# Sixteen more zero-tile products behind the context's landing, ahead of the key products

## The edit

`keep_warm` gets an option: with it, TensorE waits for the context's landing before the products. It is called a second time with 16 products behind the 42, ahead of the first key product. The products are the same (128x128 zeros in bf16, into `ps_d`).

```diff
-            def keep_warm(n):
+            def keep_warm(n, context=False):
 
                 pe.wait_ge(w_nought, 1)
+                if context:
+                    pe.wait_ge(l_c, 16)
                 for _ in range(n):
                     mm(ps_d[:, 0:P], nought[:], nought[:], start=True, stop=True)
 
-            keep_warm(42); keys(0); keys(1); keys(2); turn_x(0); values(0); values(1); queries(0); keys(3)
+            keep_warm(42); keep_warm(16, context=True); keys(0); keys(1); keys(2); turn_x(0); values(0); values(1); queries(0); keys(3)
```

## What the kernel has to compute

```python
x = x + tanh(g_xattn) * attention(layernorm(x), context, context)   # q = x@Wq+bq, k = c@Wk+bk, v = c@Wv+bv, softmax, @Wo+bo
h = layernorm(x)
shared = (silu(h @ shared_gate) * (h @ shared_up)) @ shared_down
probs = softmax(h @ router)          # the two largest of 8 are kept as coefficients
routed = sum_e coef_e * (silu(h @ gate_e) * (h @ up_e)) @ down_e
x = x + tanh(g_ffn) * (routed + shared)
```

## Where the time went without the edit

| | |
|---|---|
| time, median of 3 executions | 177.84 us (176.7 to 177.88) |
| span of the profiled execution, slowest core (core 3) | 175.6 us |
| spans of cores 0 to 7 | 173.6, 172.0, 173.9, 175.6, 173.6, 172.1, 173.9, 173.2 us |
| mean granted clock of cores 0 to 7 | 0.99, 1.00, 0.99, 1.00, 0.99, 1.00, 0.99, 0.99 |
| granted clock, cores 0, 2, 4, 6 and 7, from 8 to 10 us | 0.50 |
| granted clock, cores 1, 3 and 5, 0 to 16 us | 1.00 |
| TensorE busy | 163.1 us, 93% of the span |
| issue of the context's load | 1.73 us from the start |
| wait ahead of the key products, cores 1, 3 and 0 | 1.83, 2.04 and 2.94 us |

### Profiler output for the unedited kernel

How to read it: one execution, slowest core, us unless ns; L and a number is a source line. 1 busy time by engine, 2 the same in 40 slices (tenths; PEclk the granted TensorE clock), 3 DMA queues, 4 the chain that set the end, 5 groups by cost and what they waited for, 6 DMA issues and landing times.

```text
span 175.6 us, 3693 instructions; the slowest of 8 cores (172.0 to 175.6 us)
## 1 busy us (share of the span) xinstructions
PE 163.1 (93%) x1238; PEld 153.6 (87%) x1238; DVE 97.0 (55%) x298; ACT 99.9 (57%) x298; POOL 110.8 (63%) x142
## 2 busy tenths in 40 slices
PE   7598788877999999999999999999999999999993
PEld 7466478756898998999999999999999999999993
DVE  2044868958559288258458527266646462364342
ACT  2235999998936397686565674943317425333440
POOL 8528254999994239997760984343617857688550
PEclk9999999999999999999999999999999999999999
DMA  5996117800000240000250100000061100710001
GB/s 91 252 296 232 40 33 231 301 36 0 0 4 0 49 196 2 6 2 0 32 213 0 60 0 4 2 0 4 2 241 30 33 0 2 243 52 7 4 0 60
DMA packets 6109, 12.11 MB, mean 69 GB/s; under 512 B 709, under 2 KB 3916, under 8 KB 5580
## 3 DMA queue, kind: packets, MB, share of 16 engines
q1 hardware_dynamic: 6092, 11.89, 21.5%
HBM read 10.47 MB, written 1.08 MB: 66 GB/s over the span
## 4 chain that ended last, share of the span: by engine, by line
PE 71%; ACT 8%; DMA 8%; DVE 7%; issue 3%; SPq 1%; POOL 0%; DVEq 0%; ACTq 0%; POOLq 0%
PE ps_gu L466 30%; PE ps_d L490 13%; PE ps_c L397 7%; ACT pr L585 4%; DMA ffn_whole<-coef_scratch 4%; PE ps_c L416 3%; DMA wk<-in_wk 3%; PE ps_s L365 3%; PE ps_c L384 2%; PE ps_a L336 2%; PE ps_s L490 2%; PE ps_b L384 2%; ACT qs L575 1%; PE ps_s L344 1%; DVE wg L858 1%
## 5 line engine op out<-in xcount | busy, mean ns | idle before, releaser
L972 POOL TENSOR_TENSOR h<-hf,h 128x256 fp32r<-128x256 f32 x38 | 27.8, 736 | 15.3 <-ACT h L638 15.0
L466 PE MATMUL ps_gu<-x2T,wg 128*128 128x256 f32 x240 | 36.5, 287 | 0.3 <-issue 0.3
L466 PE MATMUL ps_gu<-x2T,wu 128*128 128x256 f32 x240 | 35.3, 282 | 0.0
L585 ACT ACTIVATE pr<-ps_s,mx 128x77 f32<-128x77 f32 x128 | 30.8, 338 | 6.9 <-DVE mx L737 6.5
L466 PEld LDWEIGHTS ps_gu<-x2T,wg 128*128 128x128 f32 x240 | 31.4, 189 | 0.6 <-issue 0.5
L466 PEld LDWEIGHTS ps_gu<-x2T,wu 128*128 128x128 f32 x240 | 31.6, 188 | 0.0
L490 PE MATMUL ps_d<-wd,h 128*128 128x256 f32 x210 | 31.5, 286 | 0.0
L967 POOL TENSOR_TENSOR hf<-hf,ffn_whole 128x256 f32<-128x256 f32 x32 | 23.3, 736 | 9.4 <-DVE hf L838 6.4
L623 ACT ACTIVATE ffn_whole<-ps_gu 128x256 f32<-128x256 f32 x31 | 11.9, 385 | 29.6 <-PE ps_gu L466 29.6
L490 PEld LDWEIGHTS ps_d<-wd,h 128*128 128x128 f32 x210 | 27.6, 189 | 0.1
L950 POOL TENSOR_TENSOR kbd<-kt,consts 128x616 fp32r<-128x616 f32 x16 | 19.5, 1221 | 11.4 <-DVE kt L721 7.3
(11 more groups left out here) (110 smaller groups left out, 243.9 us busy)
## 6 DMA issues: line engine op xcount, KB each, us to landing
ffn_whole<-coef_scratch SPq DMA_DIRECT2D x4, 1024.0 KB, 5.5
ffn_whole<-in_wg SPq DMA_DIRECT2D x2, 640.0 KB, 8.0
ffn_whole<-in_wu SPq DMA_DIRECT2D x2, 640.0 KB, 9.3
ffn_whole<-in_wd SPq DMA_DIRECT2D x2, 640.0 KB, 10.1
x<-in_x SPq DMA_DIRECT2D x4, 256.0 KB, 3.1
out<-x SPq DMA_DIRECT2D x3, 256.0 KB, 2.2
wk<-in_wk SPq DMA_DIRECT2D x1, 256.0 KB, 5.4
wq<-in_wq SPq DMA_DIRECT2D x1, 256.0 KB, 5.5
```

The costliest lines, as they stand in the source:

```text
L466: last = mm(ps_gu[:, n_ch % 2, at:at + S], w2[:, w, k, c * P:(c + 1) * P], x2T[:, b % 2, a, k], start=(n == 0), stop=(n == 3 * KD - 1))
L585: last = nc.scalar.activation(pr[:, t, m, at:at + LK], ps_s[:, s % 2, j * LK:(j + 1) * LK], ACT.Exp, bias=mx[:, s, j:j + 1])
L972: G.tensor_tensor(h2[:, n_ch % HBUF, 1], hf[:, n_ch % HBUF], f32(h2[:, n_ch % HBUF, 0]), ALU.subtract).then_inc(f_hlo, 1)
```

## Expected

The prediction took the slowest core's TensorE speed after an idle wait ahead of the keys as the bound; half of each of 2.0 to 3.6 us, about 2.6, from 177.84 gave 175.2 us, 80% between 174.0 and 177.4.

## On the chip

Change in run time: -0.58%.

| | before | changed |
|---|---|---|
| median time | 177.84 us | 176.73 us |
| ratio of the times | | 0.9942, 95% interval 0.9921 to 0.9963 |
| profiled execution: time, span of the slowest core | -, 175.6 us (core 3) | 176.65, 174.6 us (core 5) |
| spans of cores 0 to 7 | 173.6, 172.0, 173.9, 175.6, 173.6, 172.1, 173.9, 173.2 | 171.3, 173.9, 172.0, 173.9, 172.3, 174.6, 173.2, 172.8 |

The kernel became 0.58% faster, within 1% of before; 1.5% was forecast.

What follows compares the result with a forecast made beforehand.

Steps and rivals of the forecast that it cites:

- the extra products cost next to nothing: Before the key products: 16 products behind the context's landing take 1.8 us, end near 7.7, delay the keys by 0.1 us at most.
- TensorE's speed afterwards is the gain: First key to first query product: slowest core needs 6.71 us, core 1 only 3.80, same work, 2.9 us; the only possible gain.
- the slowest kind of core disappears: With the gap filled, the slowest kind of core should go, its span falling from 175.6 us by 2.0 to 3.6 us.
- the gap is filled: TensorE's 2.04 us idle on the slowest core, between the 42 zero products and the keys at 7.69, is filled by 16 products.
- The sum: Half of each gain on the slowest core's span, about 2.6 us, taken from 177.84 us gives 175.2 us.
- its 2.0 and 3.6 us: The two ends of the gain expected when the slowest core's span falls from 175.6 us to between 172.0 and 173.6.

## Looking back

### Why the forecast named the right mechanism and more than twice the gain

The forecast was 175.2 us, 2.6 us under 177.84. Measured were 176.73 us, 1.1 us less (0.9942, interval 0.9921 to 0.9963); a second comparison gave 0.994 (0.9899 to 0.9981).

**Main cause.** The time is that of the slowest of eight cores, and the change takes the cause of slowness away from some cores, not from all. What makes a core slow is TensorE at 1.2 GHz for three to four microseconds, or rising late from it, together with key weights that land late. In the kernel before, 53% (80 of 152) and 59% (66 of 112) of the cores of two comparisons had a low clock, a mean granted clock of at most 0.99 over the span; with the change it was 38% (48 of 128) in the first comparison and 21% (20 of 96) in a later one, the latter beside the 59%. With two to three in eight left, one of them was the slowest of the eight in both profiles of the changed kernel (174.6 and 174.1 us); the slowest span was 174.6 and 174.0 us in the median, against 175.1 and 175.2 in the later comparisons of before. With 84 zero products in a row at the start, tied to no landing, and 32 more in TensorE's waits between 27 and 35 us, no core had a low clock, and the slowest span was 172.8 us in the median.

**Right: the extra products cost next to nothing, and TensorE's speed afterwards is the gain.** In the profiles with the 16 products the keys began 0.1 to 0.4 us after their weights had landed, and 0.1 to 0.2 us in that of before. From the first key product to the first query product a core at full clock takes 3.8 us (7.96 to 11.74 on core 1 with the change), one whose clock falls as the keys begin 5.5 (8.69 to 14.17 on core 5), one that rises only at about 13 us 6.7 (7.69 to 14.40 before).

**Right: the slowest kind of core disappears.** The slowest profiled core of before did not rise before about 13 us and took 175.6 us, at a recorded clock of 1.00. Cores with such a record, 174.9 us or more and a clock that rounds to 1.00, were 40 among 264 before and 2 among 224 with the change; that they are all of the same kind is inferred, as only one of them has a trace. The measured 0.6% most likely comes from here. Their place was taken by cores of 173.9 to 174.6 us.

**Wrong: the gap is filled, so the slowest span falls from 175.6 to between 172.0 and 173.6 us.** It fell to 174.6 in the profile. This step took the landings of one core, 5.9 us for the context and 7.6 for the key weights, and let the 16 products fill what lay between. They fill 0.9 to 1.8 us behind the context, and the landings move by more than that between cores. With the context early (at 5.3 us) and the key weights late (8.5) the products ended at 6.51 and 2.17 us of idle time was left ahead of the keys; with the context at about 7.1, 2.26 us were left ahead of the 16. Either way the clock fell at about 8 us, and the core took 174.6 or 174.1 us. The late landing also counts by itself. The slowest core of before was 7.69 us to its keys, 6.71 from there to its queries and 161.2 for the rest; that of the changed kernel was 8.69, 5.48 and 160.4. The clock gave back 1.2 us and the rest 0.8, and the keys began 1.0 us later, which leaves 1.0 of the 2.0 that they gave back. In all four profiles with the 16 products (two of the changed kernel, two with 32 more products between 27 and 35 us) the slowest core was the one whose key weights landed last (6.0 to 6.3 us from issue), so the landing and the clock went together. A late landing does not make the slowest core alone: a core of the same execution with its keys at 8.56 us and the clock up took 173.2 us. With 84 products in a row instead, tied to no landing, no profiled core fell at the start, and the kernel took 0.9925 of the time before (0.9893 to 0.9957), which the intervals do not separate from the change. The sum had a slip besides: half-way between its 2.0 and 3.6 us lies 2.8, not 2.6, and it would have been further off.

**Missed: a core that stays fast at the start can fall later.** Two of the eight profiled cores of the changed kernel fell at 35 to 36 us, with no wait above 0.8 us ahead of it; on one of them TensorE had been busy 0.57 to 0.87 of the time in the three microseconds before. The output projection took 3.68 us on that core and 1.99 where the clock stayed, and both cores ended at 173.9 us. In the kernel with 84 products it was again two cores, and they were its slowest two. In the four profiles without products in those waits, 5 of the 23 cores that had run the keys at full speed fell there, and none of the 9 others; so few do not prove a tie. With 32 zero products in the waits between 27 and 35 us no profiled core fell there; together with the change 3 of 80 cores had a low clock. On the kernel before the same 32 products changed nothing (1.002, interval 0.9984 to 1.0057): none of its profiled cores fell there, and its slowest had lost their time at the start.

**How the loss divides is not settled.** Adding the 32 products to the change brought 0.9913 (0.9881 to 0.9945) where the change beside it on the same chip brought 0.994 (0.9899 to 0.9981), 0.17 us between the medians, and the intervals overlap. An earlier run of that kernel gave 0.9897 (0.9843 to 0.9952), from four executions. A third kind remains behind the other two: a core still at 1.2 GHz when the 16 products ran took 1.86 us for them instead of 1.05, began its keys at 8.56 us, where the weights had landed at about 8.4, and ended at 173.9. Each of the three kinds by itself put profiled cores at 173.2 to 174.6 us, so taking away one shows little while the others are left.

**Even with both places mended the forecast's 1.5% was not reached.** With 84 products at the start and the 32 in the later waits the ratio was 0.9915 (0.9892 to 0.9938). The forecast's 2.6 us counted the span of the slowest core down to near 173 us; the spans got there (172.8), but the time in that kernel lies 2.64 us above the slowest span instead of about 2.05, and why was not found.

**When the clock rises or falls differs between cores that do the same.** The same 42 products ended at 4.90 us on core 0 and at 5.65 us on core 3 of one execution of before: the clock had risen during them on the one and rose only at about 13 us on the other. The Trainium skill (TensorE: Matmul & The Clock Gate, Part 1: The HAM clock gate) says that what watches the engine's activity runs freely and does not start anew with the kernel, and that this is why the point of rising varies. The traces agree that it varies, here between cores of one execution and by several microseconds; that a free-running watch is the reason no run here shows. The forecast treated the pattern of one profile as a property of each core.

### What to carry to other kernels

Where the time is that of the slowest of several cores, count in how many cores the cause shows and in how many it would still show after the change; one of the eight sets the time. Filler work that is to keep TensorE's clock up should cover the whole spread of the landings, as the row of 84 products did, rather than hang on one landing that itself moves by over a microsecond (3.2 to 5.6 us from issue for the context among the cores of one execution). Such a row has its own cost: on a core that ran it mostly at 1.2 GHz, the keys began 1.0 us after their weights had landed. And a core that stays fast at the start can still fall in a later stretch with many short waits, so look for that stretch before counting the gain.

### What the runs showed of the hardware

- The clock fell at 35 us though TensorE had no wait longer than 0.8 us in the four microseconds before; on core 1 of the changed kernel it fell after busy shares of 0.87, 0.60 and 0.57 in three successive microseconds. On core 5 of before nearly the same shares (0.86, 0.61, 0.46) were followed by no fall.
- A recorded clock of 1.000 does not say that a core ran at 2.4 GHz: the core at 175.6 us of before and one at 173.9 us of the changed kernel with the 32 further products have it, with the first key products at about half speed (2.39 and 2.17 us instead of 1.27). The durations of one fixed row of instructions show it where the clock column does not.
- The landing of the same 256 KB (the key weights), issued at 2.20 us, took from 4.7 to 6.3 us among the eight cores of one execution of the changed kernel.
